# Sixty-four products that nobody reads, after the counting of picks

### What is the reference?

```python
xn = (x - mu) * jax.lax.rsqrt(var + LN_EPS) * gamma + beta
probs = jax.nn.softmax(jnp.einsum('bld,de->ble', xn, gate_w), axis=-1)
w, idx = jax.lax.top_k(probs, 2)
w = w / jnp.sum(w, axis=-1, keepdims=True)
cw = jnp.sum(w[..., None] * jax.nn.one_hot(idx, 8, dtype=x.dtype), axis=2)
h = jax.nn.gelu(jnp.einsum('bld,edh->eblh', xn, w1) + b1[:, None, None, :], approximate=False)
out_e = jnp.einsum('eblh,ehd->ebld', h, w2) + b2[:, None, None, :]
output = jnp.einsum('ble,ebld->bld', cw, out_e) + x
```

### What was edited?

After the two counting products, TensorE makes 64 more products, each of a 128x128 matrix of ones with 512 columns of the normalised rows. They go to bank 3 of PSUM, which nothing reads in this block. No other instruction waits for them by name, and no semaphore is raised by them.

```diff
+SPARE = 64
+
+
 def choose_slots(nc, a, xn_t, ps, slot, share, tile_expert):
...
             nc.tensor.matmul(ps[:, 1, 0:TILES * E], lower[:], flat, start=True, stop=True).then_inc(counted, 1)
             nc.tensor.matmul(ps[:, 2, 0:TILES * E], ones[:], flat, start=True, stop=True).then_inc(counted, 1)
+
+            for _ in range(SPARE):
+                nc.tensor.matmul(ps[:, 3, 0:TOK // 2], ones[:], xn_t[:, 0, 0:TOK // 2], start=True, stop=True)
```

### What did one profiled run look like?

One profiled execution on the slowest core, in us unless ns is written; L12 is line 12 of the kernel. 1 busy time (PEld: TensorE's weight loads), 2 busy tenths in 40 slices (PEclk: granted clock), 3 DMA queues, 4 the chain that ended last, 5 costly groups with the idle time before them and its releaser, 6 DMA issues. The chain is left out here.

```text
span 1810.3 us, 28535 instructions
## 1 busy us (share of the span) xinstructions
PE 1583.7 (87%) x9848; PEld 1110.3 (61%) x9848; DVE 975.5 (54%) x1776; ACT 803.2 (44%) x1679; POOL 475.2 (26%) x517
## 2 busy tenths in 40 slices
PE   0699999999999999999999995404999998579999
PEld 0466666666666666666666663404999997345566
DVE  4265565565555556556555565421333333677785
ACT  0355455454544545545454551102545543234454
POOL 1132332333333233233323331042000000643310
PEclk9999999999999999999999998556999999699999
DMA  4100000000000000000000003611112111300000
GB/s 163 32 1 13 1 12 13 1 13 12 5 9 12 13 1 13 12 1 13 13 2 12 4 1 138 234 61 62 52 53 57 55 52 52 114 24 12 24 12 24
DMA packets 60195, 63.36 MB, mean 35 GB/s; under 512 B 6860, under 2 KB 55480, under 8 KB 60088
## 3 DMA queue, kind: packets, MB, share of 16 engines
q1 hardware_dynamic: 57016, 53.55, 9.3%
q0 software_dynamic: 3072, 8.39, 1.4%
HBM read 45.41 MB, written 16.52 MB: 34 GB/s over the span
## 5 line engine op out<-in xcount | busy, mean ns | idle before, releaser
L590 DVE TENSOR_SCALAR_CACHE_REDUCE at_probs<-ps,at_ctx_nmx 128x1024 f32<-128x1024 f32 x256 | 318.6, 1282 | 301.6 <-PE ps L380 301.6
L532 ACT ACTIVATE at_pt<-ps 128x512 f32<-128x512 f32 x256 | 138.9, 595 | 487.1 <-PE ps L394 487.1
L357 POOL TENSOR_SCALAR at_probs<-at_probs,at_rden 128x1088 f32<-128x1088 f32 x256 | 296.7, 1172 | 164.2 <-DVE at_rden L598 164.2
L525 ACT ACTIVATE at_probs<-at_probs,at_nmx 128x1088 f32<-128x1088 f32 x256 | 306.4, 1202 | 7.2 <-DVE at_probs L590 6.8
L394 PEld LDWEIGHTS ps<-ident,at_probs 128*128 128x128 f32 x2048 | 227.1, 141 | 119.1 <-issue 66.1
L394 PE MATMUL ps<-ident,at_probs 128*128 128x128 f32 x2048 | 272.8, 276 | 2.4 <-ACT at_pt L532 2.4
L380 PE MATMUL ps<-at_k_nat,at_q_nat 64*128 64x512 f32 x1024 | 254.4, 615 | 5.8 <-issue 2.6
L415 PE MATMUL ps<-at_pt,at_v_tok 128*64 128x256 f32 x2048 | 249.1, 386 | 0.0
L415 PEld LDWEIGHTS ps<-at_pt,at_v_tok 128*64 128x64 f32 x2048 | 135.8, 136 | 95.0 <-issue 37.7
L604 DVE COPY at_pt<-ps 128x512 f32<-128x512 f32 x256 | 164.5, 684 | 48.4 <-PE ps L394 48.4
L352 POOL COPY at_probs<-at_s_ctx 128x128 f32<-128x128 f32 x128 | 37.0, 289 | 542.7 <-PE ps L400 396.0
(11 more groups left out here) (226 smaller groups left out, 1845.7 us busy)
## 6 DMA issues: line engine op xcount, KB each, us to landing
ex_w<-in_L_ffn_w SPq DMA_DIRECT2D x16, 1024.0 KB, 12.8
slot_rows<-zero SPq DMA_DIRECT2D x1, 4992.0 KB, 16.2
ex_rows<-slot_rows SPq DMA_DIRECT2D x39, 128.0 KB, 2.0
ex_b2r<-in_L_ffn_b SPq DMA_DIRECT2D x39, 128.0 KB, 2.9
slot_results<-ex_y SPq DMA_DIRECT2D x39, 128.0 KB, 2.7
at_w_pair<-in_L_xattn_Wkv SPq DMA_DIRECT2D x32, 128.0 KB, 2.4
x_sb<-in_x SPq DMA_DIRECT2D x1, 2048.0 KB, 8.9
at_w_pair<-in_L_xattn_Wq SPq DMA_DIRECT2D x16, 128.0 KB, 2.4
```

The source lines that it names most:

```text
L357: nc.gpsimd.tensor_scalar(cols, cols, rden[:, g % SLOTS, h:h + 1], 1.0, ALU.mult, ALU.mult).then_inc(normed, 1)
L525: nc.scalar.activation(cols, cols, ACT.Exp, bias=nmx[:, s, h:h + 1], scale=-1.0, accum_out=den[:, s, h:h + 1]).then_inc(exp_done, 1)
L532: nc.scalar.activation(pt[:, (m // 2) % 2, 0, 4 * i:4 * i + 4, (m % 2) * P:(m % 2) * P + P], ps[:, TB + i, :].rearrange("p (c q) -> p c q" ...
L590: nc.vector.tensor_scalar(probs[:, s, token_cols(h)], psf[:, 1024 * h:1024 * h + TOK], -1.0, ctx_nmx[:, t // 4, c:c + 1], ALU.mult, ALU.mi ...
```

### What were the times without the change?

| what | number |
|---|---|
| time, median of 3 | 1806.63 us (1805.68 to 1810.76) |
| profiled execution, its own time | 1812.1 us |
| its span | 1810.3 us |
| PE busy | 1583.7 us, 87% |
| DVE, ACT, POOL busy | 54%, 44%, 26% |
| mean granted TensorE clock | 0.949 |
| first scatter starts (POOL L657) | 1194.07 us |
| TensorE's first work of the experts (L905) | 1243.61 us, after 59.37 us idle |

### What was expected?

The prediction took a chain, not TensorE, to bound the kernel where the change acts: products of 57.3 us from 1184.0, then a 1.3 us join, delay the scatter 48.4 us. 1806.6 + 48.4 = 1855.0 us, range 1851.5 to 1859.5.

### Did it help?

Slower: a run takes 2.6% more time than it did.

The changed kernel takes 1857.12 us (median of 4 runs, 1855.13 to 1857.30) against 1808.70 us before (median of 4, 1805.68 to 1816.68). The ratio is 1.0258, 95% interval 1.0223 to 1.0294. The difference of the medians is 48.4 us.

What follows compares the result with a forecast made beforehand.

Steps and rivals of the forecast that it cites:

- The scatter waits for TensorE though no semaphore says so: Before GpSimd's first scatter: a join of all engines between blocks holds it until the products end, 48.4 us later.
- 64 products are 128 records of about 0.43 us at full clock, 55 us: On TensorE after the counting: the added products make 128 records of 512 columns, about 0.43 us each, 55 us together.
- The slow start adds 2.5 us: At the start of the added products: they begin at half clock, which adds 2.5 us, making 57.3 us.
- The join takes 1.3 us after them: Between the products' end near 1241.3 us and the first scatter near 1242.5: the join adds 1.3 us.
- Everything behind the scatter moves with it, because nothing else shortens: From the 32 scatters to the kernel's end: all of it moves by the same 48.4 us.
- The clock will be down again when the experts begin: At the experts: the scatter leaves TensorE idle some 50 us after the products, so no gain from clock is counted.
- A clock that is up would be worth about 2 us at the experts: At the first expert products, 5.47 us against 3.73 later: a warm clock would save about 2 us, with the turning ahead.

### Why was the prediction right?

The main cause of the loss is that the scatter of the rows stands behind a join: the next block's work starts only when the engines have finished the block before. The join waits for TensorE's last product, though nothing reads it. With the 64 products the first scatter started 1.09 us after they ended and 49.2 us after VectorE had the slots (1241.01 and 1191.81 us); before, it started 1.33 us after the slots. With 6 products in the same place, which end before VectorE does, the kernel took 1807.3 us against 1809.4 before (ratio 0.9994, 0.9983 to 1.0005). With 32 in the same place the scatter started 1.10 us after they ended, and the kernel took 1830.2 us. With all 64 put into the scatter's own block, the scatter started 1.33 us after VectorE again and the kernel took 1824.3 us, not 1857.

The prediction said 1855.0 us and 48.4 us of delay; 1857.12 us was measured, and the delay in the trace is 47.87 us. The 2.1 us between the two times are in the kernel before, whose median was 1806.6 us when the prediction was made and 1808.7 us with one run more.

Point by point:

- The scatter waits for TensorE though no semaphore says so. Right, and all four experiments fit it. One piece of its evidence was weaker than it looked: the profile's row names TensorE's sequencer as releaser before the change too, and also with 6 products, when TensorE had been idle for 2.9 us. That name alone could not have told who was late; the end of each engine's work against the first scatter does.
- 64 products are 128 records of about 0.43 us at full clock, 55 us. Right. The records start 0.429 us apart at 2.4 GHz and 0.853 us apart at 1.2 GHz. The Trainium skill, page "TensorE: Matmul & The Clock Gate", section "Wait — 56ns, not 53.3ns?", has back-to-back matmuls start their number of columns over 2.4 GHz plus 2.5 ns apart. For 512 columns that is 215.8 ns, and the trace does not agree for a float32 record: it shows 429 ns, what that rule gives for 1,024 columns. By the Trainium skill's rule the records' term would have been an estimated 27.6 us, half as large; it rested on rows of the same shape.
- The slow start adds 2.5 us. The term was a little too large. The rows that it was taken from, eight such records in 5.89 us and in 3.70 us, are 2.2 us apart, and 55 and 2.5 make 57.5 where the sum went on with 57.3. The products took 56.82 us. 56.82 us less 128 x 0.429 = 54.9 is 1.9 us, part of which is the last record's tail. The clock rose after four records at half speed, 3.5 us into the products.
- The join takes 1.3 us after them. It took 1.09. With the term before, that makes 47.9 us of delay where 48.4 was said. That the medians also differ by 48.4 is luck: the median of the kernel before is 1806.6 us from three executions, 1808.7 with a fourth, and 1809.4 from nineteen others.
- Everything behind the scatter moves with it, because nothing else shortens. Right up to the experts, 47.0 us later. In the profiled pair 3.7 us came back in the second layer, because two pieces of the same work met a higher clock; the sum had no term for that. It is within the 6.3 us over which nineteen executions of the kernel before spread.
- The clock will be down again when the experts begin, so nothing is counted for it. Right: the granted clock was 0.50 from 1246 us on, the experts began at 1290.65, and their first 32 records took 5.24 us against 5.47 before.
- A clock that is up would be worth about 2 us at the experts. Not borne out where it was tried. With 64 products in the scatter's block the clock was 1.00 when the experts began and fell within about a microsecond, and the first 32 records took 6.51 us; with 50 they took 5.97 us. In neither was the clock up for more than the last 1.5 us of these records, so what that is worth was not measured. Nothing in the sum hung on it.

### What carries over to other kernels?

Work that nobody reads is not free for that reason. In this kernel it was on the path as soon as it outlasted the slowest other engine ahead of the next join, and it cost only the part that stuck out. Before placing such filler, find the next join and compare when each engine arrives there; here VectorE left room for about 8.7 us, so 6 products cost nothing, 32 cost 20.8 us and 64 cost 48.4 us. As a way to raise the clock for the experts the products brought nothing: they ended 51, 4.6 and 3.8 us ahead of them, and none that ended closer were run. The name of a releaser behind a join is no proof of who was late; compare when each engine ended.

### What did the runs show of the hardware?

- A clock that is up when work begins need not stay up for it. With 64 products in the scatter's block TensorE was idle for 4.55 us and then had 0.7 us of small work at 2.4 GHz; the clock fell at about 1255.2 us and was at 1.2 GHz until about 1262.0. The first 32 expert records, started at 1256.39, took 6.51 us. They took 5.24 to 5.97 us in the kernels whose clock had been down for longer before they started, and came up again sooner after it.
- The clock changes at other places from one execution to the next, and that alone moves the time by some microseconds. The 7 executions of the kernel before that took 1805.35 to 1807.39 us had a mean granted clock of 0.951, the 12 that took 1809.00 to 1811.62 us had 0.949 or 0.950. The Trainium skill, page "TensorE: Matmul & The Clock Gate", section "What's actually happening", says that the chip's watch over activity runs freely and is not started by the kernel, so the same kernel can see its clock change at another point from run to run. These times and clocks agree with that. Where it happens shows in the traces of two kernels: the same work of the second layer, 16 records of 128x256, took 6.32 us in the profiled execution of the kernel before and 3.72 us in that of the changed kernel.
- Two such places gave back 3.7 us of 47 in that pair of profiled executions, and the 19 executions of the kernel before spread over 6.3 us. A single pair of profiles is no measure of a change below that size.
- 128 records on TensorE beside 32 indirect transfers issued by GpSimd slowed neither: 1.27 us from one transfer to the next with and without them, and 57.46 us for the records against 56.82 us without transfers beside them, where the clock came up 1.2 us later in the first of the two (4.6 and 3.5 us after the products began).
